# A two-layer expert kernel: DRAM arrays laid out by transfer, and the last tile's two row blocks exchanged between ScalarE and VectorE

## The chip, the cores and the metric

The kernel runs on one core of a Trainium2 chip. The core has five engines that run side by side: TensorE (PE, matrix products into PSUM), VectorE (DVE), ScalarE (ACT), GpSimd (POOL) and SyncE (SP, which here only issues transfers). 16 DMA engines move data between DRAM and the on-chip memory SBUF. Engines wait for each other and for transfers by semaphores. The metric is the device time of one execution in microseconds (us); less is better.

## What is computed

Two layers with a residual each, on x of shape 2 x 1024 x 256 in float32. Each of the two batches has an expert index.

```python
h = gelu(x @ W1 + b1)                                    # 256 -> 1024
x = x + concat([h @ W2 + b2, h @ We[idx] + be[idx]])     # 1024 -> 192 shared + 64 of the expert
x = x + x @ weight[idx].T + bias[idx]                    # 256 -> 256
```

## The kernel before

Everything lies transposed: features on the 128 partitions, tokens in columns. The 2048 tokens are four tiles (`NT`) of `TOK` = 512; the 256 features of x are two row blocks of 128 (`KI`, and `OC` for outputs), the 1024 hidden features eight (`NJ`). A step s is one tile t and one hidden block j, 32 in all.

Products are in float32r with each operand split into a high part (rounded) and a low part (the rest), so each product is three matmuls: hi by hi, lo by hi, hi by lo. ACT makes most high parts (W1's pieces in `split_w1_hi` L254, v in L259 and L261, x in L250, h by a gelu into `h_hi` L272 and one into `h_full` L273), DVE the low ones by subtraction (L345, L350, L360, L363, L382) and the high parts of what is needed first (L355, L420).

PE runs 28 warm-up matmuls (L480, L483), then `first_steps` (L488 to L526) with steps 0 to 3: twelve matmuls on halves of x's first block (L493), then whole ones (L518, L521, L523), the first row block k = 0 of all of them ahead of k = 1. After that each round is `product_a` of a step (L539 to L545, into one of four PSUM banks `a_ps`) and `product_b` of the step four behind (L560 to L562, into `y_ps`). `product_c` (L569) is the second layer, with the identity added to its weights so that it brings its residual too. Between: `residual_x1` (DVE, L395) makes x1 = y + bias + x, `split_x1_hi` (ACT, L281) and `split_x1_lo` (DVE, L401) its parts.

Loads are issued by SP in the order written (L180 to L213): W1 piece 0, x's first block in two halves (L181, L182), W1 piece 1, x's second block, W1 pieces 2, 3 and 4, W2 piece 0; then SP waits for the expert indices, which ACT loads, reads one, and issues the first part of that expert (L195), W1 piece 5, the rest of W2, the rest of the expert (L200, L202), and x and the second expert. All are rows of 128 partitions taken out of arrays that hold each partition's data in one row: w1 is `[128, 2, 8, 128]` (8 KB a row), w2 `[128, 8, 192]` (6 KB), xT `[4, 128, 2, 512]` (4 KB), an expert `[128, 1024]` (4 KB), out `[4, 128, 2, 512]` (4 KB).

In the last tile everything after y is in two halves of 256 columns. The products of the second half go to `a_ps`, those of the first to `z_ps` (`z_bank`). For every row block k of x1 and every half, PE does the high parts for both output blocks c, waits for the low part of x1, and does the low ones. DVE then adds the bias to output block 0 (`residual_out`, L412), whose transfer SP issues (L223); ACT does so with block 1 (`last_out`, L331) and issues its transfer itself (L334).

Of the kernel before, what the change touches and what calls it, by code (L numbers as in the profile page):

```python
# [27 lines left out]
P = 128  # L28
# [9 lines left out]

def two_layer_kernel(nc, xT, idx, w1, b1, w2, expert_w, expert_b, out):


    NT, _, KI, _ = xT.shape
    _, _, NJ, _ = w1.shape
    B = idx.shape[1]
    E = expert_w.shape[0]
    SH = w2.shape[2]
# [5 lines left out]


    W1_PIECES = [(0, 1, 0, 2), (0, 1, 2, FIRST), (1, 2, 0, 2), (1, 2, 2, FIRST), (0, KI, FIRST, 6), (0, KI, 6, NJ)]
    W1_BY_DVE = (0, 4)
    WE_FIRST = 4
    V_PIECES = [(0, 2), (2, 4), (4, NJ)]
# [10 lines left out]
    with ExitStack() as ctx:  # L68
# [37 lines left out]
        def columns(t):  # L106


            return [slice(0, TOK)] if t < NT - 1 else [slice(0, TOK // 2), slice(TOK // 2, TOK)]

# [4 lines left out]
        def x1_count(t, c, n):  # L115

            return OC * t + c * len(columns(t)) + n + 1
# [46 lines left out]

        block = ctx.enter_context(nc.Block())

        @block.sync
        def _(sp):
            def load_w1(n):
                sp.dma_start(w1_part(w1_raw, n), w1_part(w1, n)).then_inc(w1_in[n], 16)  # L170

            def load_w2(n):
                lo, hi = V_PIECES[n]
                sp.dma_start(w2_raw[:, lo:hi], w2[:, lo:hi]).then_inc(w2_in[n], 16)

            def load_x(t, k):
                sp.dma_start(x_raw[:, t, k], xT[t, :, k]).then_inc(x_in[t][k], 16)
# [3 lines left out]
            sp.dma_start(x_raw[:, 0, 0, 0:HALF], xT[0, :, 0, 0:HALF]).then_inc(x_first_in, 16)  # L181
            sp.dma_start(x_raw[:, 0, 0, HALF:TOK], xT[0, :, 0, HALF:TOK]).then_inc(x_in[0][0], 16)  # L182
# [9 lines left out]
            def load_expert_first(b):  # L192

                e = bass.ds(sp.value_load(idx_sb[0:1, b:b + 1], min_val=0, max_val=E - 1), 1)
                sp.dma_start(ex_raw[:, b, 0:WE_FIRST * PART],  # L195
                             expert_w[e, :, 0:WE_FIRST * PART].rearrange("e p n -> p (e n)")).then_inc(we_in[b], 16)
                return e

            def load_expert_rest(b, e):
                sp.dma_start(ex_raw[:, b, WE_FIRST * PART:],  # L200
                             expert_w[e, :, WE_FIRST * PART:].rearrange("e p n -> p (e n)")).then_inc(ex_in[b], 16)
# [12 lines left out]
            for t in range(NT):  # L214
                for n, cols in enumerate(columns(t)):
                    if t < NT - 1:
                        for c in range(OC):
                            sp.wait_ge(o_ready, out_count(t, c, n))
                            sp.dma_start(out[t, :, c, cols], o_sb[:, t % 2, c, cols]).then_inc(stored[t % 2], 16)
                    else:  # L220

                        sp.wait_ge(o_ready, OC * t + n + 1)
                        sp.dma_start(out[t, :, 0, cols], o_sb[:, t % 2, 0, cols]).then_inc(stored[t % 2], 16)  # L223
            for n in range(2):
                sp.wait_ge(stored[n], 16 * OC * sum(len(columns(t)) for t in range(n, NT, 2)))
# [21 lines left out]
        def _(act):  # L247
# [28 lines left out]
            def split_x1_hi(t, c):  # L276
                for n, cols in enumerate(columns(t)):
# [49 lines left out]
            def last_out(n, cols):  # L327

                t, c = NT - 1, OC - 1
# [4 lines left out]
                act.dma_start(out[t, :, c, cols], o_sb[:, t % 2, c, cols]).then_inc(stored[t % 2], 16)  # L334
# [3 lines left out]
            for n, cols in enumerate(columns(NT - 1)):  # L338
                last_out(n, cols)

        @block.vector
        def _(dve):
# [42 lines left out]
            def residual_x1(t, c):  # L385
# [8 lines left out]
                for cols in columns(t):  # L394
# [3 lines left out]
            def split_x1_lo(t, c):  # L398
                for n, cols in enumerate(columns(t)):
# [5 lines left out]
            def residual_out(t):  # L405
# [3 lines left out]
                for n, cols in enumerate(columns(t)):  # L409
                    for c in range(OC if t < NT - 1 else OC - 1):  # L410
# [65 lines left out]
        def _(pe):  # L476
# [92 lines left out]
            def product_c(t):  # L569
# [4 lines left out]
                for k in range(KI):  # L574
                    for n, cols in enumerate(columns(t)):
# [69 lines left out]
```

## Time and profile before

| | us |
|---|---|
| median of 3 runs | 108.56 (108.23 to 108.80) |
| the profiled execution: its own time | 108.32 |
| its span in the profile | 106.5 |
| PE busy (478 matmuls) | 102.1 |
| ACT busy, DVE busy | 59.1, 54.6 |
| DMA | 5193 packets, 7.17 MB |

PEld is TensorE loading weights, which overlaps PE. Times in the rows below are us from the start of the span, a row's second number is how long it took, and "ns" marks nanoseconds. Matmuls are pipelined: a row's duration is longer than the step from one matmul to the next. A line number with "q" behind the engine's name (SPq, ACTq) is that engine issuing a transfer.

### The profile page before, as it was taken

Reading aid. Unit: us, or ns where it says so; the run is one execution under the profiler, and the core shown is the slowest. Engines: PE = TensorE matmul, PEld = TensorE weight load, DVE = VectorE, ACT = ScalarE, POOL = GpSimd, SP = SyncE. Lnnn points to the kernel's source line nnn. Section 1 sums busy time; section 2 is a strip of 40 time slices with the busy share of each in tenths; the row PEclk is TensorE's granted clock in tenths of the full one; section 3 lists DMA queues with packets and bytes.
Section 4 is the critical chain, followed back from the end, with each engine's and each line's share of the span. In section 5 each row is a group of like instructions: output and inputs, shape, how many; then the busy total and the mean of one; then the engine's idle time right before and its main releaser. Section 6 shows DMA issues by size and latency. Waiting matters only on the chain.

```text
span 106.5 us, 1320 instructions
## 1 busy us (share of the span) xinstructions
PE 102.1 (96%) x478; PEld 85.0 (80%) x478; DVE 54.6 (51%) x98; ACT 59.1 (55%) x104; POOL 1.4 (1%) x7
## 2 busy tenths in 40 slices
PE   6989999999999999999999999999999999999980
PEld 6868888888888888888888888888888888888870
DVE  0657669776579870263228651245226820227670
ACT  5266898998689661444449480444447640440241
POOL 5000000000000000000000000000000000000000
PEclk9999999999999999999999999999999999999999
DMA  2889999000000000005000000005000000004005
GB/s 57 253 245 226 340 382 347 25 6 0 0 0 0 6 0 0 6 0 197 0 0 0 0 0 0 0 6 197 0 0 0 0 0 0 0 0 176 27 0 197
DMA packets 5193, 7.17 MB, mean 67 GB/s; under 512 B 835, under 2 KB 3139, under 8 KB 5187
## 3 DMA queue, kind: packets, MB, share of 16 engines
q1 hardware_dynamic: 4864, 6.82, 19.3%
q10 hardware_dynamic: 290, 0.26, 0.7%
q8 instruction: 4, 0.07, 0.3%
q0 software_dynamic: 32, 0.00, 0.1%
q14 instruction: 3, 0.02, 0.1%
HBM read 4.99 MB, written 2.10 MB: 67 GB/s over the span
## 4 chain that ended last, share of the span: by engine, by line
PE 89%; DMA 4%; SPq 2%; ACT 1%; issue 1%; ACTq 0%
PE y_ps L560 14%; PE y_ps L561 14%; PE y_ps L562 14%; PE a_ps L539 12%; PE a_ps L542 12%; PE a_ps L545 12%; DMA w_raw<-w 4%; PE z_ps L587 3%; PE z_ps L583 3%; PE z_ps L582 3%; PE a_ps L518 1%; ACT o_sb L331 1%; PE a_ps L523 1%; PE a_ps L521 1%; SPq L170 1%
## 5 line engine op out<-in xcount | busy, mean ns | idle before, releaser
L382 DVE TENSOR_TENSOR h_lo<-h_full,h_hi 128x512 fp32r<-128x512 f32 x32 | 22.1, 691 | 38.5 <-ACT h_full L273 38.3
L272 ACT ACTIVATE h_hi<-a_ps,b_col 128x512 fp32r<-128x512 f32 x32 | 22.1, 690 | 32.4 <-PE a_ps L545 31.5
L560 PE MATMUL y_ps<-h_hi,v_lo 128*128 128x512 f32 x64 | 24.9, 389 | 0.0
L561 PE MATMUL y_ps<-h_hi,v_hi 128*128 128x512 f32 x64 | 24.9, 389 | 0.0
L562 PE MATMUL y_ps<-h_lo,v_hi 128*128 128x512 f32 x64 | 24.9, 389 | 0.0
L273 ACT ACTIVATE h_full<-a_ps,b_col 128x512 f32<-128x512 f32 x32 | 22.0, 687 | 0.0
L539 PE MATMUL a_ps<-x_hi,w_hi 128*128 128x512 f32 x56 | 21.8, 389 | 0.0
L545 PE MATMUL a_ps<-x_hi,w_lo 128*128 128x512 f32 x56 | 21.8, 389 | 0.0
L542 PE MATMUL a_ps<-x_lo,w_hi 128*128 128x512 f32 x56 | 21.8, 389 | 0.0
L562 PEld LDWEIGHTS y_ps<-h_lo,v_hi 128*128 128x128 f32 x64 | 12.0, 188 | 2.5
L560 PEld LDWEIGHTS y_ps<-h_hi,v_lo 128*128 128x128 f32 x64 | 12.0, 188 | 2.5
L561 PEld LDWEIGHTS y_ps<-h_hi,v_hi 128*128 128x128 f32 x64 | 12.0, 188 | 2.5
L542 PEld LDWEIGHTS a_ps<-x_lo,w_hi 128*128 128x128 f32 x56 | 10.5, 188 | 2.2
L539 PEld LDWEIGHTS a_ps<-x_hi,w_hi 128*128 128x128 f32 x56 | 10.5, 188 | 2.2
L545 PEld LDWEIGHTS a_ps<-x_hi,w_lo 128*128 128x128 f32 x56 | 10.5, 188 | 2.2
L281 ACT ACTIVATE x_hi<-x_full 128x512 fp32r<-128x512 f32 (+1 forms) x10 | 5.4, 548 | 6.0 <-DVE x_full L395 5.8
L395 DVE SCALAR_TENSOR_TENSOR x_full<-y_ps,eb_col,x_raw 128x512 f32<-128x512 f32 (+1 forms) x10 | 6.0, 643 | 4.6 <-PE y_ps L562 4.5
L583 PE MATMUL z_ps<-x_hi,l_hi 128*128 128x512 f32 (+1 forms) x16 | 5.7, 362 | 0.0
L582 PE MATMUL z_ps<-x_hi,l_lo 128*128 128x512 f32 (+1 forms) x16 | 5.7, 362 | 0.0
L401 DVE TENSOR_TENSOR x_lo<-x_full,x_hi 128x512 fp32r<-128x512 f32 (+1 forms) x10 | 5.5, 581 | 0.2
L412 DVE TENSOR_SCALAR o_sb<-z_ps,eb_col 128x512 f32<-128x512 f32 (+1 forms) x7 | 4.7, 706 | 0.3 <-PE z_ps L587 0.3
L345 DVE TENSOR_TENSOR x_lo<-x_raw,x_hi 128x512 fp32r<-128x512 f32 x7 | 4.6, 687 | 0.4 <-ACT x_hi L250 0.4
(55 smaller groups left out, 71.1 us busy)
## 6 DMA issues: line engine op xcount, KB each, us to landing
x_raw<-xT SPq DMA_DIRECT2D x7, 256.0 KB, 5.6
out<-o_sb SPq DMA_DIRECT2D x6, 256.0 KB, 2.0
ex_raw<-expert_w SPq DMA_DIRECT2D x2, 384.0 KB, 5.8
w_raw<-w SPq DMA_DIRECT2D x4, 128.0 KB, 3.6
w_raw<-w SPq DMA_DIRECT2D x2, 256.0 KB, 5.0
w_raw<-w SPq DMA_DIRECT2D x2, 192.0 KB, 4.9
w_raw<-w SPq DMA_DIRECT2D x1, 384.0 KB, 5.9
x_raw<-xT SPq DMA_DIRECT2D x2, 128.0 KB, 2.6
```

Source lines behind the costliest of these rows:

```text
L272: nc.scalar.activation(h_hi[:, s % H_SLOTS], a_ps[s % A_BANKS][:], ACT.Gelu, bias=b1_col[:, j:j + 1])
L273: nc.scalar.activation(h_full[:, s % H_SLOTS], a_ps[s % A_BANKS][:], ACT.Gelu, bias=b1_col[:, j:j + 1]).then_inc(gelu_done, 1)
L382: nc.vector.tensor_tensor(h_lo[:, n], h_full[:, n], h_hi[:, n].bitcast(F32), ALU.subtract).then_inc(h_ready, 1)
L395: nc.vector.scalar_tensor_tensor(x1_full[:, t % 2, c, cols], y_ps[c][:, cols], eb_col[:, b, c:c + 1], x_raw[:, t, c, cols], ALU.add, ALU.a ...
L539: nc.tensor.matmul(bank[:], w1_hi[:, k, j], x_hi[:, t, k], start=(k == 0), stop=False)
L542: nc.tensor.matmul(bank[:], w1_hi[:, k, j], x_lo[:, t, k], start=False, stop=False)
L545: last = nc.tensor.matmul(bank[:], w1_lo[:, k, j], x_hi[:, t, k], start=False, stop=(k == KI - 1))
L560: nc.tensor.matmul(y_ps[c][:], v_lo[:, b, j, out_cols], h_hi[:, n], start=(j == 0), stop=False)
L561: nc.tensor.matmul(y_ps[c][:], v_hi[:, b, j, out_cols], h_hi[:, n], start=False, stop=False)
L562: last = nc.tensor.matmul(y_ps[c][:], v_hi[:, b, j, out_cols], h_lo[:, n], start=False, stop=(j == NJ - 1))
L582: nc.tensor.matmul(z, l1_lo[:, b, k, out_cols], hi, start=(k == 0), stop=False)
L583: nc.tensor.matmul(z, l1_hi[:, b, k, out_cols], hi, start=False, stop=False)
```

## The change

The names in a DRAM array's shape go: the host cuts each array into the pieces that one transfer moves and puts them one behind the other, each with its 128 rows touching. `stretch` takes such a piece out as `[128, n]`. This holds for xT, w1, w2, the two parts of each expert, and out; the small arrays (indices, b1, expert biases) stay. Shapes in SBUF, the cut into transfers and their order stay.

In the last tile ACT now takes output block 0 and DVE (with SP's transfer) block 1. And for the last row block of x1, k = 1, PE waits for high and low part of x1 together and does all three products of block 0, then all three of block 1.

```diff
+    def stretch(a, first, length):
+        return a[first * P:(first + length) * P].rearrange("(p n) -> p n", p=P)
...
-                sp.dma_start(w1_part(w1_raw, n), w1_part(w1, n)).then_inc(w1_in[n], 16)
+                lo = sum((k1 - k0) * (j1 - j0) for k0, k1, j0, j1 in W1_PIECES[:n]) * P
+                k0, k1, j0, j1 = W1_PIECES[n]
+                part = stretch(w1, lo, (k1 - k0) * (j1 - j0) * P)
+                sp.dma_start(w1_part(w1_raw, n), part.rearrange("p (k j c) -> p k j c", k=k1 - k0, j=j1 - j0))\
+                    .then_inc(w1_in[n], 16)
...
-                sp.dma_start(w2_raw[:, lo:hi], w2[:, lo:hi]).then_inc(w2_in[n], 16)
+                sp.dma_start(w2_raw[:, lo:hi].rearrange("p j c -> p (j c)"),
+                             stretch(w2, lo * SH, (hi - lo) * SH)).then_inc(w2_in[n], 16)
...
-                sp.dma_start(x_raw[:, t, k], xT[t, :, k]).then_inc(x_in[t][k], 16)
+                sp.dma_start(x_raw[:, t, k], stretch(xT, (t * KI + k) * TOK, TOK)).then_inc(x_in[t][k], 16)
...
-                             expert_w[e, :, 0:WE_FIRST * PART].rearrange("e p n -> p (e n)")).then_inc(we_in[b], 16)
+                             expert_w[e, 0:P * WE_FIRST * PART].rearrange("e (p n) -> p (e n)", p=P)).then_inc(we_in[b], 16)
...
+                        c = OC - 1
                         sp.wait_ge(o_ready, OC * t + n + 1)
-                        sp.dma_start(out[t, :, 0, cols], o_sb[:, t % 2, 0, cols]).then_inc(stored[t % 2], 16)
+                        sp.dma_start(out_part(t, c, n), o_sb[:, t % 2, c, cols]).then_inc(stored[t % 2], 16)
...
             def last_out(n, cols):
-                t, c = NT - 1, OC - 1
+                t, c = NT - 1, 0
...
-                    for c in range(OC if t < NT - 1 else OC - 1):
+                    for c in range(0 if t < NT - 1 else OC - 1, OC):
...
                         pe.wait_ge(x1_hi_ready, x1_count(t, k, n))
+                        if t == NT - 1 and k == KI - 1:
+                            pe.wait_ge(x1_lo_ready, x1_count(t, k, n))
+                            for c in range(OC):
+                                z, out_cols = z_bank(c, n)[:, cols], slice(c * P, (c + 1) * P)
+                                nc.tensor.matmul(z, l1_lo[:, b, k, out_cols], hi, start=False, stop=False)
+                                nc.tensor.matmul(z, l1_hi[:, b, k, out_cols], hi, start=False, stop=False)
+                                nc.tensor.matmul(z, l1_hi[:, b, k, out_cols], lo, start=False, stop=True)\
+                                    .then_inc(z_done, 1)
+                            continue
```

The last twelve matmuls of PE before: z_ps and a_ps are the first and second half of columns, the number behind them is the output block, `l1` the second layer's weights.

```order
L582 MATMUL z_ps0<-x1_hi,l1_lo 128x256 [waits x1_hi_ready]
L583 MATMUL z_ps0<-x1_hi,l1_hi 128x256
L582 MATMUL z_ps1<-x1_hi,l1_lo 128x256
L583 MATMUL z_ps1<-x1_hi,l1_hi 128x256
L587 MATMUL z_ps0<-x1_lo,l1_hi 128x256 [waits x1_lo_ready]
L587 MATMUL z_ps1<-x1_lo,l1_hi 128x256
L582 MATMUL a_ps0<-x1_hi,l1_lo 128x256 [waits x1_hi_ready]
L583 MATMUL a_ps0<-x1_hi,l1_hi 128x256
L582 MATMUL a_ps1<-x1_hi,l1_lo 128x256
L583 MATMUL a_ps1<-x1_hi,l1_hi 128x256
L587 MATMUL a_ps0<-x1_lo,l1_hi 128x256 [waits x1_lo_ready]
L587 MATMUL a_ps1<-x1_lo,l1_hi 128x256
```

The same twelve in the changed kernel:

```order
L607 MATMUL z_ps0<-x1_hi,l1_lo 128x256 [waits x1_lo_ready,x1_hi_ready]
L608 MATMUL z_ps0<-x1_hi,l1_hi 128x256
L609 MATMUL z_ps0<-x1_lo,l1_hi 128x256
L607 MATMUL z_ps1<-x1_hi,l1_lo 128x256
L608 MATMUL z_ps1<-x1_hi,l1_hi 128x256
L609 MATMUL z_ps1<-x1_lo,l1_hi 128x256
L607 MATMUL a_ps0<-x1_hi,l1_lo 128x256 [waits x1_lo_ready,x1_hi_ready]
L608 MATMUL a_ps0<-x1_hi,l1_hi 128x256
L609 MATMUL a_ps0<-x1_lo,l1_hi 128x256
L607 MATMUL a_ps1<-x1_hi,l1_lo 128x256
L608 MATMUL a_ps1<-x1_hi,l1_hi 128x256
L609 MATMUL a_ps1<-x1_lo,l1_hi 128x256
```

The wait for the low part of x1 has moved from ahead of the fifth matmul of each half to ahead of the first, and output block 1 is now finished three matmuls behind block 0, in place of one.

The end of ACT before, the last output's work and its transfers:

```order
L331 ACTIVATE o_sb<-z_ps1,eb_col 128x256 [waits z_done,stored1,eb_in1]
L334 DMA out<-o_sb 128x256 [waits o_last_ready]
L331 ACTIVATE o_sb<-a_ps1,eb_col 128x256 [waits z_done]
L334 DMA out<-o_sb 128x256 [waits o_last_ready]
L68 UNCONDITIONAL_BRANCH
```

And in the changed kernel:

```order
L355 ACTIVATE o_sb<-z_ps0,eb_col 128x256 [waits z_done,stored1,eb_in1]
L358 DMA out<-o_sb 128x256 [waits o_last_ready]
L355 ACTIVATE o_sb<-a_ps0,eb_col 128x256 [waits z_done]
L358 DMA out<-o_sb 128x256 [waits o_last_ready]
L87 UNCONDITIONAL_BRANCH
```

ACT reads output block 0 where it read block 1; DVE, the other way round. SP's list of transfers keeps its rows, their order and their shapes.

## Rows read from the trace of the kernel before

**Rows 1.** A stretch: length; busy PE, PEld, DVE, ACT, POOL; clock, DMA share, GB/s.
```profile
8.00:101.00 93.00, 93.00 (x413) 77.00 (x413) 48.98 (x84) 53.63 (x93) 0.00 (x0) 1.00 0.16 56
```

**Rows 2.** The chain of waits, 0 to 12 us: start, duration, what.
```profile
1.66 0.43 SPq L182
...
3.09 4.13 DMA w_raw<-w
...
7.24 0.43 ACT w_hi L254
...
7.80 0.47 PE a_ps L518
```

**Rows 3.** Order of time, 3.7 to 12 us: start, duration, instruction, idle before.
```profile
3.76 0.29 DVE L420 CAST x_hi<-x_raw 128x256 fp32r<-128x256 f32 x1 [0.32 <-DMA x_raw<-xT]
...
4.20 0.47 PE L493 MATMUL a_ps<-x_hi,w_hi 128*128 128x256 f32 x2
...
4.42 0.42 ACT L289 ACTIVATE x_hi<-x_raw 128x256 fp32r<-128x256 f32 x1 [1.62 <-DMA x_raw<-xT]
...
4.91 0.49 PE L493 MATMUL a_ps<-x_hi,w_hi 128*128 128x256 f32 x2
...
7.12 0.39 PE L523 MATMUL a_ps<-x_hi,w_lo 128*128 128x512 f32 x1
...
11.22 0.29 DVE L363 TENSOR_TENSOR v_lo<-ex_raw,v_hi 128x128 fp32r<-128x128 f32 x1
...
11.98 0.39 PE L560 MATMUL y_ps<-h_hi,v_lo 128*128 128x512 f32 x1
```

**Rows 4.** Busy time by stretch in the head, columns as in rows 1.
```profile
2.00:2.50 0.50, 0.50 (x8) 0.50 (x6) 0.00 (x0) 0.50 (x1) 0.26 (x2) 1.00 0.74 199
2.50:3.00 0.50, 0.50 (x7) 0.50 (x6) 0.00 (x0) 0.29 (x2) 0.14 (x1) 1.00 0.65 217
...
6.00:6.50 0.50, 0.50 (x4) 0.39 (x4) 0.21 (x1) 0.50 (x1) 0.00 (x0) 1.00 0.66 139
6.50:7.00 0.50, 0.50 (x4) 0.42 (x3) 0.35 (x1) 0.12 (x1) 0.00 (x0) 1.00 0.70 194
7.00:7.50 0.50, 0.50 (x3) 0.07 (x1) 0.35 (x1) 0.26 (x1) 0.00 (x0) 1.00 1.00 342
2.00:7.00 5.00, 4.94 (x38) 4.41 (x36) 2.54 (x7) 2.26 (x5) 0.41 (x2) 1.00 0.79 224
```

**Rows 5.** Loads issued at 0.75 and 6.33 us: KB, us to landing.
```profile
w_raw<-w SPq DMA_DIRECT2D x1, 128.0 KB, 2.4
...
ex_raw<-expert_w SPq DMA_DIRECT2D x1, 128.0 KB, 3.1
```

**Rows 6.** Order of time, from 101.5 us to the end.
```profile
101.59 0.81 DVE L401 TENSOR_TENSOR x_lo<-x_full,x_hi 128x256 fp32r<-128x256 f32 x2
...
101.85 0.28 PE L582 MATMUL z_ps<-x_hi,l_lo 128*128 128x256 f32 x1
...
102.33 0.40 PE L587 MATMUL z_ps<-x_lo,l_hi 128*128 128x256 f32 x2
...
102.72 0.48 DVE L412 TENSOR_SCALAR o_sb<-z_ps,eb_col 128x256 f32<-128x256 f32 x1 [0.32 <-PE z_ps L587]
...
102.85 0.47 ACT L331 ACTIVATE o_sb<-z_ps,eb_col 128x256 f32<-128x256 f32 x1 [0.91 <-PE z_ps L587]
...
103.23 0.98 SPq L223 DMA_DIRECT2D out<-o_sb  x2
...
104.28 0.34 ACTq L334 DMA_DIRECT2D out<-o_sb  x1
```

**Rows 7.** Transfers, 102 to 106.5 us in 40 slices; issues near 103.9 and 104.3.
```profile
GB/s 0 0 0 0 0 0 0 0 0 0 0 0 0 0 0 0 0 0 155 346 346 319 337 355 328 319 355 355 337 346 337 319 110 0 0 0 0 0 0 0
...
out<-o_sb SPq DMA_DIRECT2D x1, 128.0 KB, 1.8
...
out<-o_sb ACTq DMA_DIRECT2D x1, 128.0 KB, 1.8
```

More of the change, by code:

```diff
@@ L36, with x_pieces, columns, out_pieces @@
 QUARTER = TOK // 4
+W1_PIECES = [(0, 1, 0, 2), (0, 1, 2, FIRST), (1, 2, 0, 2), (1, 2, 2, FIRST), (0, 2, FIRST, 6), (0, 2, 6, 8)]
+W1_BY_DVE = (0, 4)
+V_PIECES = [(0, 2), (2, 4), (4, 8)]
+WE_FIRST = 4
+def x_pieces(NT, KI):
+    return [(0, 0, 0, HALF), (0, 0, HALF, TOK)] + [(t, k, 0, TOK) for t in range(NT) for k in range(KI) if t + k > 0]
+def columns(t, NT):
+    return [slice(0, TOK)] if t < NT - 1 else [slice(0, HALF), slice(HALF, TOK)]
+def out_pieces(NT, OC):
+    return [(t, c, cols) for t in range(NT) for c in range(OC) for cols in columns(t, NT)]
 def two_layer_kernel(nc, xT, idx, w1, b1, w2, expert_w, expert_b, out):
-    NT, _, KI, _ = xT.shape
-    _, _, NJ, _ = w1.shape
+    _, NJ = b1.shape
     B = idx.shape[1]
-    E = expert_w.shape[0]
-    SH = w2.shape[2]
+    E, _, KI2 = expert_b.shape
+    KI = KI2 // 2
+    NT = xT.shape[0] // (KI * P * TOK)
+    SH = w2.shape[0] // (NJ * P)
     D = KI * P
@@ L163, in w1_part, with out_part @@
             return w[:, k0:k1, j0:j1]
+        def out_part(t, c, n):
+            cols = columns(t, NT)[n]
+            return stretch(out, (t * OC + c) * TOK + cols.start, cols.stop - cols.start)
         block = ctx.enter_context(nc.Block())
@@ L214, in _ @@
             for t in range(NT):
-                for n, cols in enumerate(columns(t)):
+                for n, cols in enumerate(columns(t, NT)):
                     if t < NT - 1:
@@ L218, in _ @@
                             sp.wait_ge(o_ready, out_count(t, c, n))
-                            sp.dma_start(out[t, :, c, cols], o_sb[:, t % 2, c, cols]).then_inc(stored[t % 2], 16)
+                            sp.dma_start(out_part(t, c, n), o_sb[:, t % 2, c, cols]).then_inc(stored[t % 2], 16)
                     else:
+                        c = OC - 1
                         sp.wait_ge(o_ready, OC * t + n + 1)
-                        sp.dma_start(out[t, :, 0, cols], o_sb[:, t % 2, 0, cols]).then_inc(stored[t % 2], 16)
+                        sp.dma_start(out_part(t, c, n), o_sb[:, t % 2, c, cols]).then_inc(stored[t % 2], 16)
             for n in range(2):
-                sp.wait_ge(stored[n], 16 * OC * sum(len(columns(t)) for t in range(n, NT, 2)))
+                sp.wait_ge(stored[n], 16 * OC * sum(len(columns(t, NT)) for t in range(n, NT, 2)))
         def w2_of(n):
@@ L276, in split_x1_hi @@
             def split_x1_hi(t, c):
-                for n, cols in enumerate(columns(t)):
+                for n, cols in enumerate(columns(t, NT)):
                     act.wait_ge(x1_ready, x1_count(t, c, n))
@@ L643 @@
     got = np.asarray(r.results[0]["out"])
-    return np.ascontiguousarray(got.transpose(0, 3, 2, 1)).reshape(B, N, D)
+    y, at = np.empty((NT, KI, P, TOK), got.dtype), 0
+    for t, c, cols in out_pieces(NT, KI):
+        n = P * (cols.stop - cols.start)
+        y[t, c, :, cols] = got[at:at + n].reshape(P, -1)
+        at += n
+    return np.ascontiguousarray(y.transpose(0, 3, 1, 2)).reshape(B, N, D)
```

33 lines of the change are left out of this document (16 added, 17 removed).

## Prediction

> **What bounds the kernel now.** First I read one long stretch: from 8 to 101 us TensorE (PE) is busy 93.00 of 93.00 us at the full granted clock (1.00, so 2.4 GHz) while DVE and ACT are busy for half of it [rows 1]. The change removes no matmul, so that stretch can be shifted, not shortened. What is left is the head (until PE runs without gaps) and the tail (behind the last products). The head I read in the chain of waits [rows 2]: the sixth transfer of SP, the third piece of W1, is issued at 3.09 and lands 4.13 us later, ACT rounds it at 7.24, PE goes on at 7.80. In the order of time PE's last matmul before that begins at 7.12 [rows 3] and holds its slot for 0.23 us (93.00 us for 413 matmuls [rows 1]), so PE stood from 7.35 to 7.80: this one landing costs 0.45 us. Before it, PE's first real product begins at 4.20, behind DVE's rounding of x's first half at 3.76, for which DVE had waited 0.32 us; the products on x's second half begin at 4.91, behind ACT's rounding from 4.42 to 4.84, for which ACT had waited 1.62 us [rows 3]. So three landings set the head: both halves of x (just before 3.76 and 4.42 us) and W1's third piece (7.22).
>
> **Part 1, the layout.** The rows of a transfer lay 8 KB apart (W1), 6 KB (W2) or 4 KB (x, experts, output); now each transfer reads or writes one unbroken stretch. Number, order, shapes and row lengths of the transfers stay, and with them SP's issue times.
>
> What can it give? The table of half microseconds has the bytes moved and the busy share of the 16 DMA engines [rows 4]; one divided by the other is the rate while busy. With 1 KB rows of W1 it is 342 GB/s at 7.0 us, and with x alone, also 1 KB rows, 217/0.65 = 334 at 2.5. But it is 199/0.74 = 269 at 2.0 (W1's first piece), 139/0.66 = 211 at 6.0 and 194/0.70 = 277 at 6.5, where W1's third and fourth pieces are under way. So 1 KB rows are not slow as such; something keeps the engines busy without bytes, mostly in pieces of W1, whose rows lie widest apart. That is what the layout may cure; that spacing is the reason the trace does not show.
>
> If it is: up to W1's third piece 5 x 128 KB and one of 256 KB are read, 0.92 MB. At 340 GB/s that is 2.7 us from some 1.8 us, when data begin to move, so 4.5 us; and from its issue at 3.09 plus 2.4 us, what the first piece took from issue to landing with nothing ahead of it [rows 5], comes 5.5 us. The later binds: 5.5 us in place of 7.22, and 6.8 would do, since PE has its own work until 7.35. The gap of 0.45 us goes. Ahead of it, W1's first piece at 340 in place of 269 GB/s takes 0.39 us of data in place of 0.49, so x's first half behind it lands 0.1 us earlier; the second half, issued at 1.66 [rows 2], could land at 1.66 + 2.4 = 4.06 in place of some 4.40, 0.34 us earlier. The dense row of matmuls moves by 0 (only the late landing is cured) to 0.34 us (both halves count). Sum of the head: 0.45 to 0.8 us; I take 0.6, since the start at 4.20 hangs on the first half, for which the rows promise 0.1.
>
> What is late next? The first product into y begins at 11.98 and needs W2's low part, which DVE ends at 11.22 + 0.29 = 11.51 [rows 3]: 0.47 us spare. That chain hangs on the first gelu, which waits for PE, and moves up with it. Its loads must be there in time: the last of them, the first expert piece, issued at 6.33 when SP has read the index, lands 3.1 us later, at 9.4 [rows 5]; its high and low part take some 0.3 us each (the low one 0.29 [rows 3]), so it holds y back only before 10.1 or so. So 0.6 us earlier at the head should be 0.6 us earlier at the tail.
>
> A rule bears on it. By the Trainium skill, page "DMA: Bandwidth & Descriptors", section "Rules for kernel authors", the tile's shape in SBUF fixes at build time how many descriptors a transfer has and how large they are; by it alone the layout is worth nothing, the first rival below. The same page, section "Latency and other measured facts", reports lower rates of copies whose rows lie 512 KiB or more apart, and recommends a contiguous layout; the rows here are 4 to 8 KB apart.
>
> **Part 2, the tail.** Before, PE ended each half with the high parts of both row blocks (101.85), then the low ones (102.33) [rows 6]. Slots are 0.12 us (four between these) and a matmul ends 0.28 us after it began, so block 0 of the first half was done at 102.61, block 1 at 102.73. Now PE waits for the low part of x1 ahead of the high ones. DVE makes the two low halves from 101.59 in 0.81 us [rows 6], the first done at 102.0. With 0.07 us to PE (4.84 to 4.91) or 0.15 (3.76 + 0.29 to 4.20 [rows 3]) PE starts at 102.09 to 102.17: a new stall of 0.24 to 0.32 us, and all behind it on PE is that late. The blocks, too, come one behind the other.
> - ACT, now with block 0: its product is done at start + 0.24 + 0.28 = 102.61 to 102.69. ACT began 0.12 us behind its product, at 102.85, and issued its second transfer at 104.28 [rows 6]; these 1.43 us are its own chain (work, issue, work). Now it issues at 104.16 to 104.24, 0.04 to 0.12 us earlier.
> - DVE, now with block 1: the second half's is the twelfth matmul, done at start + 11 x 0.12 + 0.28 = 103.69 to 103.77. Plus 0.11 us to DVE (102.72 behind 102.61), 0.48 of work, 0.03 to SP's issue (103.23 behind 103.20): SP issues at 104.31 to 104.39. Before, it did at 103.23 + 0.98 - 0.33 = 103.88.
>
> Both kinds take 1.8 us from issue to landing [rows 7]. The end was 104.28 + 1.8; now it is SP's, 0.03 to 0.11 us later. And the last two transfers, 0.40 us apart before, are about 0.15 apart. 128 KB takes 0.39 us at 340 GB/s, the rate of the 1 KB rows there (319 to 355 [rows 7]), so the second may queue up to 0.24 us, or nothing. Together 0.03 to 0.35 us slower; I take 0.1, nearest to the row without queueing. The output already moves at that rate, so its layout gains nothing; a loss by it would be within what I keep for queueing.
>
> **The sum.** 108.32 us, the profiled execution (a span of 106.5 and 1.8 around it), - 0.6 + 0.1 = 107.82. The median of the three runs, 108.56, is 0.24 above it: 108.06, said as 108.05.
>
> **The rivals.**
> 1. *The layout gives nothing*: the engines' empty busy time comes from elsewhere (the memory itself, other queues). For it: the 342 GB/s at 7.0 are W1's too, with the same spacing as the 211 at 6.0. Against it: x alone has 334 where W1 alone has 269. Only the tail is left: 108.56 + 0.1 = 108.7.
> 2. *The stretch is worse*, on the other side: 16 engines now read within 128 KB at a time, where the rows were spread over 0.5 to 1 MB, and meet in one part of the memory. Place: W1's third piece, since PE already stands there; it decides as soon as that lands after 7.22, each tenth going straight to the end. If the head moved 194 GB/s, as at 6.5, in place of the mean over 2 to 7 us, 224 [rows 4], the 5.4 us from 1.8 to 7.22 would be 6.2: 0.8 us, with the tail 109.5. No row shows it, none excludes it.
> 3. *The tail costs its upper bound* and only the gap of 0.45 us goes: 108.56 - 0.45 + 0.35 = 108.5. It decides where DVE's low part comes 0.2 us or more after PE could start.
> 4. *The tail costs nothing* and the head gives its 0.8: 107.8.
>
> **How the numbers follow.** Forecast (head cured, 107.8 to 108.3) 0.43; rival 1 0.30; rival 2 0.10; rival 3 0.07; rival 4 0.10. Half a per cent, 0.54 us, is about what a measurement of this kernel can tell from no change, so faster is below 108.02. A little over half of the forecast's case lies there, and rival 4: 0.35. Above 109.1 lies rival 2 and a sliver of rival 1: 0.12. The rest, 0.53, is no change. The range holds forecast, rivals 1, 3 and 4 with their bounds: 107.5 to 108.95; rival 2 stays out.
>
> **What would show it.** Right in the head: W1's third piece lands by 6.8 us, PE's gap at 7.35 is gone, the rate while busy from 6 to 7 us is above 330 GB/s. Right in the tail: PE stalls 0.24 to 0.32 us ahead of the third group of products, ACT's last issue comes ahead of SP's, SP's ends the chain. Wrong in the head if the landing stays at 7.2, or another piece (W1's fourth, the experts) takes its place; wrong in the tail if PE does not stall there or ACT still ends last.

## The result, and the profile after

| | before | after |
|---|---|---|
| median of 6 runs each, us | 108.48 (107.95 to 108.80) | 109.76 (109.06 to 110.09) |
| the profiled execution: own time, span, outside | 108.32, 106.5, 1.8 | 109.76, 106.6, 3.2 |

The ratio is 1.012, with a 95% interval of 1.009 to 1.015: the change costs 1.3 us, where 0.4 us of gain had been forecast. The span, which is all that the views of engines show, is 0.1 us longer. "Outside" is an execution's own time less its span: 2.0 to 3.2 us in the six executions of after, median 3.0, and 1.7 to 1.8 us in the profiled execution of the kernel before and in every one of it in the comparisons below. So the loss lies where neither chain nor order of time has a row. The ratios leave out executions over 1.5% above the fastest of their kernel, while the medians and "outside" keep them, and in three kernels below (e1, e6 and e15) those left out, one of 8, three of 12 and one of 6, are executions with 2.9 to 3.3 us outside, so that their ratios understate the loss.

**The head.** The chain of waits of after, 0 to 8 us (start, duration, what), has no load in it any more, while that of before stood on W1's third piece for 4.13 us [rows 2]:

```profile
1.01 2.31 PE z_ps L504 x20
3.32 0.85 PE a_ps L507 x8
4.17 1.60 PE a_ps L517 x12
5.76 0.04 issue
5.81 0.50 PE a_ps L542
...
6.77 0.23 PE a_ps L542
```

In the order of time of after, the rows that answer to [rows 3] and [rows 6], the new waits of the head and the new stall at the tail:

```profile
3.51 0.29 DVE L444 CAST x_hi<-x_raw 128x256 fp32r<-128x256 f32 x1 [0.41 <-DMA x_raw<-xT]
...
3.95 0.51 PE L517 MATMUL a_ps<-x_hi,w_hi 128*128 128x256 f32 x2
4.07 0.42 ACT L313 ACTIVATE x_hi<-x_raw 128x256 fp32r<-128x256 f32 x1 [1.26 <-DMA x_raw<-xT]
...
5.34 0.42 ACT L278 ACTIVATE w_hi<-w_raw 128x256 fp32r<-128x256 f32 x1 [0.85 <-DMA w_raw<-w]
5.37 0.40 PE L517 MATMUL a_ps<-x_lo,w_hi 128*128 128x256 f32 x2
...
5.80 0.19 PEld L542 LDWEIGHTS a_ps<-x_hi,w_hi 128*128 128x128 f32 x1 [0.25 <-ACT w_hi L278]
...
6.19 0.63 ACT L274 ACTIVATE x_hi<-x_raw 128x512 fp32r<-128x512 f32 x1 [0.43 <-DMA x_raw<-xT]
...
7.31 0.43 PE L542 MATMUL a_ps<-x_hi,w_hi 128*128 128x512 f32 x1
...
7.60 0.50 PE L545 MATMUL a_ps<-x_lo,w_hi 128*128 128x512 f32 x1
...
7.94 0.49 PE L547 MATMUL a_ps<-x_hi,w_lo 128*128 128x512 f32 x1
...
11.70 0.39 PE L584 MATMUL y_ps<-h_hi,v_lo 128*128 128x512 f32 x1
...
101.27 0.82 DVE L425 TENSOR_TENSOR x_lo<-x_full,x_hi 128x256 fp32r<-128x256 f32 x2
101.29 0.40 PE L621 MATMUL a_ps<-x_lo,l_hi 128*128 128x256 f32 x2
...
101.84 0.35 PE L607 MATMUL z_ps<-x_hi,l_lo 128*128 128x256 f32 x1
...
102.55 0.47 ACT L355 ACTIVATE o_sb<-z_ps,eb_col 128x256 f32<-128x256 f32 x1 [0.92 <-PE z_ps L609]
...
103.05 0.38 ACTq L358 DMA_DIRECT2D out<-o_sb  x1
...
103.40 0.97 SPq L247 DMA_DIRECT2D out<-o_sb  x2
...
103.53 0.48 DVE L436 TENSOR_SCALAR o_sb<-a_ps,eb_col 128x256 f32<-128x256 f32 x1 [0.16 <-PE a_ps L609]
103.98 0.36 ACTq L358 DMA_DIRECT2D out<-o_sb  x1
```

Both halves of x are rounded 0.25 and 0.35 us earlier than before, PE's first product starts at 3.95 in place of 4.20, and the gap of 0.45 us is gone. But nearly all that the gap cost is lost elsewhere. PE waits 0.2 us ahead of 5.81 for W1's second piece, which ACT rounds at 5.34 in both kernels; and the next products begin at 7.31, 7.60 and 7.94, some 0.3 us apart in place of 0.23, the one at 7.60 behind the low part of x's second block, which ACT rounded at 6.19, later than before:

```profile
5.34 0.42 ACT L254 ACTIVATE w_hi<-w_raw 128x256 fp32r<-128x256 f32 x1 [0.49 <-DMA w_raw<-w]
...
5.99 0.63 ACT L250 ACTIVATE x_hi<-x_raw 128x512 fp32r<-128x512 f32 x1 [0.24 <-DMA x_raw<-xT]
```

PE enters y at 11.70 in place of 11.98: from its first product to there it is 7.75 us, and before 7.78. So in this pair of profiles the head gains 0.28 us, the earlier start and hardly more.

The other profiles say the same, and more. I take the seven with the old layout and nothing put in at PE's start (before, e1, e4, e5, e11, e12, e13), and the six with the new one and the full warm-up (after, e2, e3, e9, e10, e14). The medians of PE's first product are 4.20 and 3.94 us, those from there to y 7.73 and 7.74. The gap ahead of W1's third piece, which the prediction read in one profile, stands in before, e1 and e4 (0.45 to 0.78 us), as 0.11 in e11, and not at all in e5, e12 and e13. What varies more is PE itself: from its first product to its thirteenth it takes 1.6 to 2.8 us over all 20 profiles, and the slower it is there, the later it comes to the third piece. In e10 the row of the same kind as that at 5.37 above is longer, and all twelve matmuls are:

```profile
4.51 0.63 PE L517 MATMUL a_ps<-x_lo,w_hi 128*128 128x256 f32 x2
```

One such matmul lasts 0.42 us in place of 0.28 and the next follows after 0.21 in place of 0.12. Nearly twice the slot would fit the lower of TensorE's two clock levels, 1.2 in place of 2.4 GHz, but the granted clock of e10 from 2 to 7 us reads 1.00, so the reason stays open.

At the tail, the last two products of the group ahead of the stall start at 101.29 and 101.41, so the next slot was 101.53: PE stalls 0.31 us. The output is issued last by SP, at 103.40 + 0.97 - 0.33 = 104.04, and by ACT at 103.98. These two landings (SP's first) are, from the issues of after:

```profile
out<-o_sb SPq DMA_DIRECT2D x1, 128.0 KB, 2.1
...
out<-o_sb ACTq DMA_DIRECT2D x1, 128.0 KB, 2.0
```

Both were 1.8 before [rows 7]. From the start of DVE's last low parts to the last landing it is 104.04 + 2.1 - 101.27 = 4.87 us, and before 104.28 + 1.8 - 101.59 = 4.49: the tail costs 0.38 us, 0.08 of it up to the issue and 0.3 in the landing. This part hardly varies: from DVE's last low parts to the end of the span it is 4.95 to 4.97 us in all eleven profiles with the old tail, and 5.34 to 5.41 in the seven with the whole new one. And from PE's first product into y to those low parts it is 89.6 us in all 20. So what a change in the head gives is read off where PE enters y.

**Behind the span.** The program's instructions, too, come by DMA, on the page's queue q8. Before, its row is `q8 instruction: 4, 0.07, 0.3%` (transfers, MB, share), four blocks of 16 KB each, fetched at 21.8, 43.1, 69.6 and 99.9 us. Of after the page has three:

```profile
DMA packets 5191, 7.15 MB, mean 67 GB/s; under 512 B 834, under 2 KB 3138, under 8 KB 5186
...
q8 instruction: 3, 0.05, 0.2%
```

The fourth is found by asking for transfers later than the span. Of before, DMA from 99 to 101 us, with PE busy:

```profile
DMA packets 1, 0.02 MB, mean 8 GB/s; under 512 B 0, under 2 KB 0, under 8 KB 0
...
q8 instruction: 1, 0.02, 3.8%
```

Of after, DMA from 106 to 110 us:

```profile
DMA packets 1, 0.02 MB, mean 4 GB/s; under 512 B 0, under 2 KB 0, under 8 KB 0
...
q8 instruction: 1, 0.02, 1.8%
```

And by stretch, of after (columns as in rows 1; the last two numbers are the DMA share and GB/s):

```profile
106.00:107.00 1.00, 0.00 (x0) 0.00 (x0) 0.00 (x0) 0.00 (x0) 0.00 (x0) 0.72 0.00 0
107.00:108.00 1.00, 0.00 (x0) 0.00 (x0) 0.00 (x0) 0.00 (x0) 0.00 (x0) 0.50 0.00 0
108.00:109.00 1.00, 0.00 (x0) 0.00 (x0) 0.00 (x0) 0.00 (x0) 0.00 (x0) 0.50 0.07 16
```

A block that before was there by 101 us, under work, is fetched from 108.8 us on, when nothing else runs; 1.8% of 16 engines over 4 us is 1.15 us, close to the 3.16 - 1.82 = 1.34 us by which the time outside grew. That is an observation on one profile. The runs below test whether it is the loss, and what moved it.

### The profile page after: what moved, and what is told of

Read it like the earlier page. It is cut to its first block, busy times and chain, and to the rows that moved or that the text cites. A ratio compares the mean times of both kernels' runs of the same rounds, so it can differ in the third digit from the quotient of the medians.

```text
span 106.6 us, 1322 instructions
## 1 busy us (share of the span) xinstructions
PE 102.3 (96%) x478; PEld 85.0 (80%) x478; DVE 54.3 (51%) x98; ACT 59.0 (55%) x104; POOL 1.4 (1%) x7
## 2 busy tenths in 40 slices
DMA packets 5191, 7.15 MB, mean 67 GB/s; under 512 B 834, under 2 KB 3138, under 8 KB 5186
## 4 chain that ended last, share of the span: by engine, by line
PE 95%; DVE 1%; ACT 0%; issue 0%
PE y_ps L584 14%; PE y_ps L585 14%; PE y_ps L586 14%; PE a_ps L566 12%; PE a_ps L563 12%; PE a_ps L569 12%; PE z_ps L617 3%; PE z_ps L621 3%; PE z_ps L616 3%; PE z_ps L504 2%; PE a_ps L542 2%; PE a_ps L517 1%; PE a_ps L545 1%; PE a_ps L547 1%; PE a_ps L507 1%; DVE x_full L419 0%
## 5 line engine op out<-in xcount | busy, mean ns | idle before, releaser
L563 PE MATMUL a_ps<-x_hi,w_hi 128*128 128x512 f32 x56 | 21.8, 389 | 0.0
L566 PE MATMUL a_ps<-x_lo,w_hi 128*128 128x512 f32 x56 | 21.8, 389 | 0.0
L569 PE MATMUL a_ps<-x_hi,w_lo 128*128 128x512 f32 x56 | 21.8, 389 | 0.0
L617 PE MATMUL z_ps<-x_hi,l_hi 128*128 128x512 f32 (+1 forms) x14 | 5.2, 374 | 0.0
L616 PE MATMUL z_ps<-x_hi,l_lo 128*128 128x512 f32 (+1 forms) x14 | 5.2, 374 | 0.0
```

Of the source, the lines that this page charges most:

```text
L563: nc.tensor.matmul(bank[:], w1_hi[:, k, j], x_hi[:, t, k], start=(k == 0), stop=False)
L566: nc.tensor.matmul(bank[:], w1_hi[:, k, j], x_lo[:, t, k], start=False, stop=False)
L569: last = nc.tensor.matmul(bank[:], w1_lo[:, k, j], x_hi[:, t, k], start=False, stop=(k == KI - 1))
L616: nc.tensor.matmul(z, l1_lo[:, b, k, out_cols], hi, start=(k == 0), stop=False)
L617: nc.tensor.matmul(z, l1_hi[:, b, k, out_cols], hi, start=False, stop=False)
```

## The experiments

The comparisons, each with its own runs of the kernel before on the same chip (medians of those 108.39 to 108.56 us). "Outside" is the median of the time less the span, with its ends where they are over 0.3 us apart. "Block" is where the last 16 KB of instructions are fetched in the profile, in us from the span's start; in two profiles no such transfer was recorded, both of executions with little outside (1.9 us in e4, 2.0 in e6).

| kernel | median us | ratio [95%] | outside | block |
|---|---|---|---|---|
| e1_two_waits | 109.36 | 1.0065 [1.0028, 1.0102] | 2.6 (1.9 to 3.3) | 109.2 |
| e2_one_wait | 108.30 | 0.9986 [0.9969, 1.0002] | 1.8 | 99.4 |
| e3_layout_only | 107.96 | 0.9953 [0.9935, 0.9972] | 1.8 | 99.6 |
| e4_tail_only | 110.07 | 1.0127 [1.0084, 1.0169] | 3.1 (1.9 to 3.4) | none recorded |
| e5_tail_one_wait | 108.86 | 1.0043 [1.0021, 1.0065] | 1.8 | 99.4 |
| e6_fewer_warm | 109.02 | 1.0045 [1.0010, 1.0080] | 2.1 (1.8 to 3.3) | none recorded |
| e7_two_at_start | 108.60 | 1.0001 [0.9975, 1.0027] | 1.8 | 99.8 |
| e8_sixteen_at_start | 110.01 | 1.0163 [1.0132, 1.0194] | 1.8 | 98.1 |
| e9_swap_only | 108.00 | 0.9958 [0.9939, 0.9976] | 1.8 | 99.6 |
| e10_order_only | 108.29 | 0.9985 [0.9966, 1.0003] | 1.8 | 100.2 |
| e11_one_extra | 108.49 | 1.0001 [0.9984, 1.0017] | 1.9 | 102.5 |
| e12_two_earlier | 108.40 | 0.9995 [0.9979, 1.0012] | 1.8 | 99.9 |
| e13_last_only | 108.53 | 1.0004 [0.9986, 1.0023] | 1.8 | 99.8 |
| e14_pad_eight | 108.34 | 0.9999 [0.9976, 1.0023] | 1.8 | 97.1 |
| e15_ten_fewer | 109.61 | 1.0099 [1.0080, 1.0118] | 2.6 (1.8 to 3.2) | 108.9 |
| e16_w1_only | 108.46 | 0.9971 [0.9944, 0.9998] | 1.8 | 100.5 |
| e17_all_but_w1 | 108.25 | 0.9976 [0.9954, 0.9997] | 1.8 | 99.3 |
| e18_x_only | 108.18 | 0.9983 [0.9958, 1.0008] | 1.8 | 99.8 |

The theory: the two waits that the change adds to PE's last two groups push the last instruction block behind the span. Before, no matmul of the last groups had two waits; after, the first of each k = 1 group waits for x1's high and low part, and each second wait stands as an instruction of its own: the page counts 1320 instructions before and 1322 after, and both are PE's. Its program grows from 999 instructions to 1001, the two standing at places 966 and 979. The rivals: the layout, the order of the products, or the mere number of instructions.

**Which part of the change is it?** e3 has the new layout alone (against after):

```diff
-                t, c = NT - 1, 0
+                t, c = NT - 1, OC - 1
...
-                        if t == NT - 1 and k == KI - 1:
-                            pe.wait_ge(x1_lo_ready, x1_count(t, k, n))
-                            ... all three products of a block, one block behind the other
```

> The new layout of the DRAM arrays with the tail of before (TensorE's instructions as many as before). Theory A: 0.2 to 0.5 us faster than before, the head's gain alone. Theory B (layout costs time, in unprofiled runs or behind the span): 1.0 us or more slower. Theory C: faster by the head's gain, 0.2 to 0.5 us.

e4 has the new tail alone (against before):

```diff
+                        if t == NT - 1 and k == KI - 1:
+                            pe.wait_ge(x1_lo_ready, x1_count(t, k, n))
+                            for c in range(OC):
...
-                t, c = NT - 1, OC - 1
+                t, c = NT - 1, 0
```

> The new tail (both waits, exchanged blocks) with the arrays laid out as before. Theory A: 1.0 to 1.5 us slower than before, with the fetch of instructions after the span. Theory B: within 0.2 us of before. Theory C (the new order itself costs): 1.0 us or more slower, but inside the span.

The layout alone is 0.5 us faster, the tail alone 1.3% slower, with the time outside long: the loss belongs to the tail and the gain to the layout.

**Is it the waits, or the tail's order?** e1 puts two waits into the kernel before that are always met, since DVE's x1 is there before its high part; e2 is after without the wait for the high part, which the low part's implies; e5 is e4 with the same edit.

```diff
@@ e1, against before @@
                         pe.wait_ge(x1_hi_ready, x1_count(t, k, n))
+                        if t == NT - 1 and k == KI - 1:
+                            pe.wait_ge(x1_ready, x1_count(t, k, n))
@@ e2, against after; e5, against e4 @@
-                        pe.wait_ge(x1_hi_ready, x1_count(t, k, n))
+                        if not (t == NT - 1 and k == KI - 1):
+                            pe.wait_ge(x1_hi_ready, x1_count(t, k, n))
```

> The kernel before, with two more waits on TensorE in the last tile (ahead of the last two groups of products, on counts of x1_ready that have long been reached). No layout and no exchange of blocks. Theory A (the loss lies behind the span and comes from TensorE's instruction stream being two instructions longer, so that one more 16 KB block of instructions is fetched at the end): time 1.0 to 1.4 us over before, span as before (106.5 +- 0.3), a fetch of instructions after 106.5 us. Theory B (the loss comes from the new layout) and theory C (it comes from the new order of the tail): no difference, within 0.2 us of before.

> The changed kernel without the two waits for the high part of x1 in the last row block (the wait for the low part implies them, since the low part is made from the high one). Layout and tail as changed; TensorE has as many instructions as before the change. Theory A: the loss of 1.2 us goes, and what the head gained shows: 0.2 to 0.5 us faster than before, no fetch of instructions after the span. Theory B or C: as the changed kernel, 1.0 to 1.4 us slower than before.

> The new tail on the old layout, with one wait (low part of x1) in place of two, so TensorE has 999 instructions as before the change, in place of 1001. Theory A (two instructions more delay a fetch): the 1.3 us that the tail alone with both waits cost falls to what the tail itself costs, 0.1 to 0.4 us slower than before; no fetch behind the span. Rival: the order of the tail is itself the cause: 1 us or more slower still.

Two waits that hold nobody up cost 0.65% by themselves, with 2.6 us outside. The profile is that of e1's slowest execution, which the ratio leaves out (110.29 us, 3.3 outside). DMA of e1 from 106 to 110 us:

```profile
DMA packets 42, 0.04 MB, mean 11 GB/s; under 512 B 16, under 2 KB 41, under 8 KB 41
...
q8 instruction: 1, 0.02, 2.1%
```

Taken out of after, they give 1.3% back (1.0118 against 0.9986) and outside is 1.8 in each execution. DMA of e2 from 99 to 101 us:

```profile
DMA packets 1, 0.02 MB, mean 8 GB/s; under 512 B 0, under 2 KB 0, under 8 KB 0
...
q8 instruction: 1, 0.02, 2.8%
```

So the waits are the loss, not the layout and not the order. e2 computes in the same order as after and still loses to e3: 108.30 against 107.96. That 0.34 us is the rest of the tail, taken up below.

**Is it their number?** e7 adds two waits at PE's very start (1001 instructions), e8 sixteen (1015); e6 is after with one warm-up less, e15 with five less, ten instructions in all (a matmul is two, with its weight load).

```diff
@@ e7, against before (e8: 33 in place of 5; two of them share an instruction) @@
-            pe.wait_ge(warm_set, 1)
+            for _ in range(5):
+                pe.wait_ge(warm_set, 1)
@@ e6, against after (e15: 15) @@
-WARM = 20
+WARM = 19
```

> The changed kernel with both waits and one warm-up matmul fewer (19 in place of 20, two instructions less, 999 again). Theory A: 0 to 0.4 us faster than before the change, like the changed kernel with one wait. Rival A2 (the second wait in the tail does it, not the count): still 1.0 to 1.3 us slower.

> The kernel before with two more instructions on TensorE (waits that are already met) at the very start, ahead of the warm-up: 1001 in place of 999. Nothing in the tail is touched. Theory A (the number of instructions counts, not where the two stand): some or all executions 1.0 to 1.3 us longer, outside the span, with the last instruction fetch behind the span. Rival A2 (only waits ahead of the last products do it): no difference, within 0.2 us.

> The kernel before with sixteen more instructions on TensorE at the very start: 1015 in place of 999. Theory A with a threshold (beyond some number an additional block is fetched late): as long as or longer than with two, 1.0 to 1.4 us over before in every execution. Theory A as a matter of phase (the two happen to fall badly): may be gone again, within 0.3 us of before; up to 0.3 us more for the sixteen instructions themselves.

> The changed kernel, both waits kept, with five warm-up matmuls fewer (ten instructions less, all behind stands ten earlier in the stream). Theory L: the other way round than with seven more: 2.9 us or more outside the span in all or most executions, or, if the block is then not needed before the end, 1.8 us in all. Theory M: a mixture as with one warm-up matmul fewer (half of the executions above 2.5 us). Up to 0.2 us may be added where the shorter warm-up shows in the head.

The count falls as a cause, on both sides: e7 has as many as after and loses nothing, e6 has 999, as many as before, and e15 991, and they lose 0.45% and 1.0%, with up to 3.3 and 3.2 us outside. (Not all of e15's loss is outside: the median of its spans is 107.2 us, that of after's 106.75.) e8 is slow for another reason, inside the span. Its chain of waits, 0 to 8 us:

```profile
0.98 1.74 issue
2.73 2.29 PE z_ps L480 x20
```

Before, the first warm-up runs at 1.01. Sixteen waits that were met long ago thus hold an idle PE for 1.72 us, 0.11 each, and the start of products with it; the time outside stays 1.8.

**Is it their place?** e11 keeps e1's first wait alone (place 966), e13 its second (979); e12 puts two into the last steps ahead of the tail (929 and 936). e14 is after, with both waits, and seven met ones more in the dense part, which shift everything behind them by seven.

```diff
@@ e11, against before (e13: n == 1) @@
+                        if t == NT - 1 and k == KI - 1 and n == 0:
+                            pe.wait_ge(x1_ready, x1_count(t, k, n))
@@ e12, against before, ahead of product_b(s, [c]) @@
+                    if c == OC - 1 and s >= STEPS - 2:
+                        pe.wait_ge(gelu_done, s)
@@ e14, against after, behind the wait for gelu_done @@
+                if 9 <= s < 16:
+                    pe.wait_ge(a_done, 1)
+                    pe.wait_ge(warm_set, 1)
```

> The kernel before with one more separate wait instruction on TensorE in place of two, ahead of the last but one group of products. Theory F (a separate wait instruction among the last 26 instructions keeps the next instruction block from being fetched ahead): some executions carry 2.9 to 3.3 us outside the span in place of 1.8, median 0.3 to 1.3 us over before. Theory G (it takes two): all carry 1.8, time within 0.15 us of before (0.1 us for the instruction at most).

> The kernel before with two more separate wait instructions on TensorE, ahead of the last two groups of products into y, so 35 instructions earlier than in the changed kernel; they are met long before. Theory F (only waits behind the point where the last block is fetched, at 99.5 us, count): 1.8 us outside the span, time within 0.2 us of before. Rival H (any further waits near the end do it): 2.9 us or more outside the span in some executions, median 0.5 us or more over before.

> The kernel before with one more separate wait on TensorE, ahead of the very last group of products (13 instructions later than in the run with one extra wait). There the last instruction fetch slid from 99.9 to 102.5 us and cost nothing. Theory J (the fetch is asked for when TensorE's sequencer, running ahead, passes a fixed point of the stream between the two places): fetch at 99 to 100 us again, 1.8 us outside the span, time within 0.1 us of before. Theory K (the point lies behind both): fetch at 102.5 us or later, time within 0.3 us of before.

> The changed kernel, both waits kept, with seven separate waits (already met) put into the dense part of TensorE's program, so that all behind them stands seven instructions later in the stream. Theory L (the fetch hangs on a fixed place in the stream, so what counts is where the two late waits stand against it): the outside time changes for every execution, most likely back to 1.8 us, and the time is 0 to 0.4 us faster than before. Theory M (only the two late waits count, wherever they stand in the stream): as the changed kernel, 2.9 to 3.3 us outside the span in most executions, 1.0 to 1.3 us slower.

e11, e12 and e13 lose nothing. e11 moves the block, to 102.5 us, still under the tail. DMA of e11 from 101 to 104 us:

```profile
q8 instruction: 1, 0.02, 1.9%
```

e14, with nine separate waits more than before, is as fast as before, and its block comes early. DMA of e14 from 94 to 99 us:

```profile
DMA packets 274, 0.51 MB, mean 103 GB/s; under 512 B 30, under 2 KB 30, under 8 KB 273
...
q8 instruction: 1, 0.02, 1.7%
```

Seven instructions in another place undo a loss of 1.3 us that two had made. What is shown is this: on the old tail it takes both waits (e1 against e11 and e13), two elsewhere do nothing (e7, e12), and with both in place what stands ahead of them decides too (e14). The fetches follow the length of PE's program, which speaks for their being PE's: the second comes at 40.3 us in place of 43.1 in e8 and e14, the third at 71.8 in place of 69.6 in e15. That the two waits count by where they stand against a fixed place in the program (theory L) is the reading that e14 suggests, and it isn't shown: e14's seven are waits too, and e15, which moves everything the other way, came out as the mixture that theory M had. The rule by which the chip asks for the block is open. I had thought that PE reads ahead until a wait stops it, which fits e11 (the separate wait runs at 101.4 us, the block comes at 102.5) and e13, but in e1 the same wait runs at 101.6 and the block comes at 109.2.

**The rest of the tail.** e9 is the new layout with the blocks exchanged and the old order of products; e10 is the new order (with one wait) and the blocks not exchanged.

```diff
@@ e9, against after: this branch of product_c taken out @@
-                        if t == NT - 1 and k == KI - 1:
-                            pe.wait_ge(x1_lo_ready, x1_count(t, k, n))
@@ e10, against e2 @@
-                t, c = NT - 1, 0
+                t, c = NT - 1, OC - 1
```

> New layout, output blocks exchanged between ACT and DVE, but TensorE's last products in the order of before (no wait for the low part ahead of the high ones, 999 instructions). The layout alone was 0.5 us faster than before, layout with exchange and new order (one wait) 0.15 us. Theory D (the new order costs, by TensorE's stall of 0.3 us): this one is as fast as the layout alone, 0.4 to 0.6 us faster than before. Rival E (the exchange costs, or the two transfers that now fall together do): 0.1 to 0.3 us faster only.

> New layout, the new order of TensorE's last products with one wait, but the output blocks not exchanged: ACT takes block 1, the later one. Theory D: the stall of 0.3 us delays ACT's chain in full and it is last: 0 to 0.2 us faster than before, so the slowest of these. Rival E: 0.4 us or more faster than before.

The exchange gains nothing (e9 against e3: 108.00 and 107.96), the order costs 0.3 us with the exchange (e2, 108.30, against e9) or without it (e10, 108.29, against e3). The whole tail is e2 against e3, 0.34 us, and on the old layout e5 against before, 0.43% or 0.47 us. The profiles part it more finely. From DVE's last low parts to the end of the span it is 4.96 us in e3, 5.04 in e9, 5.19 in e10 and 5.34 in e2: the exchange alone costs 0.08, the order alone 0.23, both 0.38. In e10 the last two issues are 0.64 us apart (104.20 and 104.84), so there it is PE's stall and not a queue.

**Which array gives the gain?** e16 has W1 alone in stretches, e17 all but W1, e18 x alone, all with the old tail.

```diff
@@ e16, against before @@
-                sp.dma_start(w1_part(w1_raw, n), w1_part(w1, n)).then_inc(w1_in[n], 16)
+                part = w1[lo * P:(lo + (k1 - k0) * (j1 - j0) * P) * P].rearrange("(p n) -> p n", p=P)
@@ e17, against e3 @@
-                part = stretch(w1, lo, (k1 - k0) * (j1 - j0) * P)
+                sp.dma_start(w1_part(w1_raw, n), w1_part(w1, n)).then_inc(w1_in[n], 16)
@@ e18, against before @@
-                sp.dma_start(x_raw[:, t, k], xT[t, :, k]).then_inc(x_in[t][k], 16)
+                sp.dma_start(x_raw[:, t, k], stretch(xT, (t * KI + k) * TOK, TOK)).then_inc(x_in[t][k], 16)
```

> The kernel before with W1 alone cut into unbroken stretches; every other array as it was, the tail as it was. Theory of the prediction (the 8 KB spacing of W1's rows is what empties the engines' time): W1 carries the gain of the whole layout, 0.4 to 0.5 us, so 107.9 to 108.1 us, and the third piece lands by 6.8 us. Rival (any array counts as it is moved, x above all, since both halves of x set the start): W1 alone gives a third of it at most, 108.3 us or more.

> Everything of the new layout but W1, which keeps its rows 8 KB apart; the tail as it was. Theory of the prediction: within 0.15 us of the kernel before, 108.3 to 108.55 us, and W1's third piece still lands at 7.0 to 7.3 us. Rival (the other arrays give it): 107.9 to 108.1 us.

> The kernel before with x alone cut into unbroken stretches (4 KB apart before). Theory of the prediction: x alone moved at 334 GB/s already, so nothing to gain, 108.35 to 108.55 us. Rival (x's halves start the products, and its landing alone is what was cured): 108.0 to 108.2 us.

Neither theory holds for W1 and the rest. W1 gives 0.3%, all others 0.2%, x alone 0.2% (its median lies in the rival's range, but its interval takes in none), and 0.29 + 0.24 is about the 0.47 of the whole. The medians' intervals overlap, so which gives more stays open; that W1 gives all of it does not. The landings show how it is shared (us from issue, the first four transfers of SP and the sixth, one profile of each kernel):

| layout | W1 first piece | x half 1 | x half 2 | W1 second piece | W1 third piece |
|---|---|---|---|---|---|
| old (9 profiles) | 2.3 to 2.4 | 2.5 to 3.1 | 2.5 to 3.0 | 3.0 to 3.2 | 3.2 to 4.6, median 4.1 |
| new (8 profiles) | 2.0 to 2.1 | 2.1 to 2.5 | 2.3 to 2.7 | 2.2 to 2.5, in after 3.2 | 3.2 to 3.8, median 3.3 |
| W1 alone (e16) | 2.0 | 2.4 | 2.8 | 2.7 | 3.2 |
| all but W1 (e17) | 2.5 | 2.4 | 2.4 | 3.0 | 3.3 |
| x alone (e18) | 2.5 | 2.4 | 2.3 | 3.1 | 3.2 |

W1's first and second piece and x's second half go by their own layout; x's first half doesn't tell them apart. The third piece is early in all three, but it was in e5 and e7 too (3.2), which have the old layout, so one profile of each doesn't show what cured it. Loads issued near 3.09 us, in e17, where W1 has its old rows:

```profile
w_raw<-w SPq DMA_DIRECT2D x1, 128.0 KB, 3.3
```

## Why the prediction was wrong

**The failed step** is the first line of the sum: "108.32 us, the profiled execution (a span of 106.5 and 1.8 around it)". The 1.8 was carried as a constant. It became 3.0 (the median of after's executions), and these 1.2 us are more than all other terms together. Behind it stands Part 2, which priced the waits by what PE waits for, 0.24 to 0.32 us, and not as two more instructions in its program; no rival had a price outside the span. The rival on the slow side (2, a worse stretch in the head, 109.5) came close in its number and has nothing to do with it: e3 is faster.

**The head: the size came out, the path to it only in part.** Forecast 0.45 to 0.8, taken 0.6; e3 measures 0.5 us (0.3 to 0.7). The third piece lands at 3.09 + 3.4 = 6.5 us (at most 6.8 forecast), the gap is gone, the first half of x came 0.25 us earlier where the rows promised 0.1. Rival 1, that the layout gives nothing, is refuted. But the sum's main term, the gap of 0.45, was read in one profile and stands in four of the nine of the old layout, and curing it did not shorten PE's way to y: the median is 7.7 us from the first product on either layout. "What is late next?" looked at y alone and passed over W1's second piece and x's second block, which stop PE at 5.81 and 7.60. What the profiles show is the start, 0.25 us earlier, and y, 0.28 us; that the median time gained 0.5 is in part luck of the sum, and what gives the rest stays open. By the Trainium skill, page "DMA: Bandwidth & Descriptors", section "Rules for kernel authors", the tile's shape in SBUF fixes the descriptors, and by this alone the layout should be worth nothing. The trace agrees on the descriptors: the packets are the same in number but for two of the instruction queues (5193 before, 5191 after). The measured 0.5 us decides on the time: the layout counts as well. That the spacing of 4 to 8 KB is what costs is the likely reason; no run separates it from where an array lies. Wrong was the reason in its narrow form, "mostly in pieces of W1, whose rows lie widest apart": all but W1 gains as well (e17, and perhaps x alone, e18, whose interval takes in none). The rate while busy from 6 to 7 us was to be above 330 GB/s, and is 258/0.89 = 290 and 325/1.06 = 307, from these rows of after:

```profile
6.00:6.50 0.50, 0.50 (x3) 0.34 (x3) 0.21 (x1) 0.31 (x1) 0.00 (x0) 1.00 0.89 258
6.50:7.00 0.50, 0.50 (x4) 0.41 (x3) 0.15 (x1) 0.50 (x2) 0.00 (x0) 1.00 1.06 325
```

It was 211 and 277 before [rows 4].

**The tail: right in its path, mis-sized in the landing.** The stall is 0.31 us (0.24 to 0.32), ACT's last issue is ahead of SP's (103.98, 104.04), SP's ends the chain, and up to the issue it is 0.08 us late (0.03 to 0.11). The term that was too small is the queueing, "up to 0.24 us, or nothing": 0.3 us in the profile, since the last two transfers are now 0.06 us apart, not 0.15. I took 0.1 for the whole tail, with a bound of 0.35; e2 against e3 measures 0.34, e5 against before 0.47, the profiles 0.38.

Put together: - 0.5 (e3) + 0.35 (tail, e2 against e3) + 1.2 (outside) = + 1.05 us, measured + 1.3; the rest is within the intervals. Without the two waits the change comes out at e2's 108.30 us, 0.14% below before, with none inside the interval.

## What to carry to other kernels

Compare the time less the span of both kernels before reading any chain: if it moved, ask for DMA behind the span's end and look at the instruction queue, and take a wait that another implies out of the code. Two redundant waits in PE's last instructions weren't free here, and seven more instructions elsewhere cured it, so time each edit with its program as it will ship. An output order that brings the two last transfers to the same moment makes both land later (2.0 and 2.1 us in place of 1.8). And read a gap in several profiles before you price it: the one of 0.45 us that this prediction built on is in less than half of them. The best version found keeps the old tail and takes the layout alone: e3 at 107.96 us, 0.47% faster than before (0.28 to 0.65%), and 1.6% faster than the change as made.

## What the runs showed that I had not expected

- **The instruction block.** Where a 16 KB block of PE's program comes behind the work, the time outside is 1.2 to 1.3 us longer, and it hangs on a few instructions: fetched at 97.1, 99.8, 102.5 or 109 us, it costs nothing, nothing, nothing or all. The Trainium skill, page "Advanced Engine Details and Errata", section "ISA Cache", gives cache lines of 16 KB, 256 instructions; the trace agrees (4 transfers, 0.07 MB, for 999 instructions). What starts a fetch, and why e1, e6 and e15 lose in some executions more than in others (outside 1.8 to 3.3 us for one program) stays open.
- **A separate wait costs an idle PE 0.11 us** even where it is met (e8), and nothing where PE has matmuls queued: in e14 seven of them in the dense part left the time at 108.34.
- **Whether a load's rows touch in DRAM matters in the head.** With the same packets and rows of 1 KB, a load of 128 KB with nothing ahead of it lands after 2.0 to 2.1 us as one stretch and after 2.3 to 2.5 with its rows 8 KB apart.
- **PE's first products run at two speeds.** From the first product to the thirteenth it takes 1.6 to 2.8 us in the 20 profiles, on either layout (1.7 to 2.4 in the seven of the old one above, 1.7 to 2.8 in the six of the new), and since all from y on is alike, this spread goes into the time, unless a late landing would have stopped PE anyway. Its reason stays open.
